# Step size from ScalarE's softplus and one clip, and the first B row spread by TensorE, in a selective-scan and experts kernel

## Chip, cores and metric

The kernel runs on the 8 cores of one Trainium2 chip. The metric is the device time of the slowest core, in microseconds, as the median of several executions.

## What is computed

A selective-scan block and a top-2 mixture of 8 experts, each between layer norms with a residual, on x of 4 x 1024 x 128. The parts that matter here:

```python
u = silu(causal_depthwise_conv(u))                          # 256 channels
dt = (u @ dt_in_w + dt_in_b) @ dt_out_w + dt_out_b + dt_bias  # rank 64
dt = jnp.clip(jax.nn.softplus(dt), 0.001, 0.1)
b = jnp.tanh(u @ b_proj_w + b_proj_b)                       # 16 states
c = jnp.tanh(u @ c_proj_w + c_proj_b)
a = -jnp.exp(a_log)
# per token: h = exp(dt * a) * h + dt * u * b ;  y = sum over states of h * c
y = selective_scan(u, dt, b, c, a, d) * silu(z)
x = x + layernorm(y @ out_proj_w + out_proj_b + residual)
x = x + layernorm(mixture_of_experts(layernorm(x)))
```

## The kernel before

Each core owns 512 tokens of one sequence, with channels on partitions in two halves of 128, and also computes u, dt and B of the 512 tokens before them (`c = BEFORE`, in reverse order). For each of the 16 states it sums what those tokens leave behind: ScalarE makes exp(a * running sum of dt) (`reach`), GpSimd and VectorE multiply dt * u by the B row spread over partitions, and VectorE multiplies and accumulates into `carry`. A B row comes to all partitions by a store to HBM and a broadcast load. Between these states, at the places that `OWN_PIECES` name, the same engines prepare u, dt, B, C and z of the own tokens (`c = OWN`). ScalarE's `reach` of a state goes into one of two pairs of PSUM banks and waits until VectorE has used the state two before it. Then come the scans of the own tokens (384 and 128 at a time) and the experts, interleaved.

Of the kernel before, what the change touches and what calls it, by code (L numbers as in the profile page):

```python
# [8 lines left out]
ALU = mybir.AluOpType  # L9
# [4 lines left out]
P = 128  # L14
T = 512
# [12 lines left out]


def log1p_factors():  # L30

    lo, hi = np.expm1(DT_MIN), np.expm1(DT_MAX)
    nodes = (lo + hi) / 2 + (hi - lo) / 2 * np.cos((np.arange(5) + 0.5) * np.pi / 5)
    quartic = np.polyfit(nodes, np.log1p(nodes) / nodes, 4)
    roots = [r for r in np.roots(quartic) if r.imag > 0]
    out = []
    for r in roots:
        lead = np.sqrt(np.sqrt(quartic[0]))
        out.append((float(lead), float(-lead * r.real), float((lead * r.imag) ** 2)))
    return float(np.log(lo)), float(np.log(hi)), out  # L40
# [19 lines left out]
def mamba_moe(nc, x_before, x_own, first_w, tap_line, tap_rows, rest_w, w1, w2, out, taps, states, n_exp, inner, d_ff):  # L60
# [4 lines left out]
    W = H * T  # L65
# [8 lines left out]
    ln_lo, ln_hi, ((r1, o1, k1), (r2, o2, k2)) = log1p_factors()  # L74
# [20 lines left out]
    with ExitStack() as ctx:  # L95
# [15 lines left out]
        hi_dt = sb("hi_dt", H)  # L111
        lo_dt = sb("lo_dt", H)
        onehot = sb("onehot", states * P, BF16)
        neg_half = sb("neg_half", 2 * TT)
        act_const = sb("act_const", 2)
        no_carry = sb("no_carry", H)
        w1_sb = sb("w1_sb", n_exp * d_ff)
# [17 lines left out]
        sq1, sq2, u2_before = (early[:, k * W:(k + 1) * W] for k in range(3))  # L135
# [8 lines left out]
        e_x = sb("e_x", W)  # L144
# [16 lines left out]
        ud = e_x  # L161
# [10 lines left out]
        def two(name, per_token, tokens=SUB):  # L172
# [48 lines left out]
        u_done, u_tanh, u2_ready, rcb_done, rank_taken, bc_taken, dtx_done, dtx_bound = (  # L221
            sem(n) for n in ("u_done", "u_tanh", "u2_ready", "rcb_done", "rank_taken", "bc_taken", "dtx_done",
                             "dtx_bound"))
        e_exp, e_square, dt_half, dt_ready, later_ready, dtu_first, dtu_ready = (
            sem(n) for n in ("e_exp", "e_square", "dt_half", "dt_ready", "later_ready", "dtu_first", "dtu_ready"))
# [6 lines left out]
        b_stored = [sem(f"b_stored{c}") for c in range(2)]  # L232
        b_spread = [sem(f"b_spread{q}") for q in range(len(GROUPS))]
# [33 lines left out]
        def b_loaded(s):  # L267
            return b_spread[[s < s1 for _, s1 in GROUPS].index(True)]

# [98 lines left out]
        def square_of(c, h):  # L368

            return half(sq1, h) if c == BEFORE else half(GU[OWN], h)  # L370
# [36 lines left out]
        def _(sp):  # L407
# [7 lines left out]
            for c in range(2):  # L415

                sp.wait_ge(bc_taken, c + 1)
                sp.dma_start(b_rows[c], bcT[c][B_AT:B_AT + states, :]).then_inc(b_stored[c], 16)
                if c == OWN:
                    sp.dma_start(c_rows, bcT[OWN][C_AT:C_AT + states, :]).then_inc(c_stored, 16)  # L420
                sp.wait_ge(b_stored[c], 16)
                for q, (s0, s1) in enumerate(GROUPS):
                    if c == OWN:

                        sp.wait_ge(db_pool, s1)
                        sp.wait_ge(db_vector, sum(s < s1 for s in VECTOR_HALF))
                    sp.dma_start(b_bc[:, s0 * T:s1 * T],
                                 b_rows[c:c + 1, s0:s1, :].rearrange("a s t -> a (s t)")
                                 .to_broadcast([P, (s1 - s0) * T])).then_inc(b_spread[q], 16)
                if c == BEFORE:  # L430
                    sp.dma_start(w1_sb[:, :], w1).then_inc(experts_loaded, 16)
                    sp.dma_start(w2_sb[:, :], w2).then_inc(experts_loaded, 16)
# [14 lines left out]
        def _(pool):  # L447
# [33 lines left out]
            gp.memset(act_const[:, 0:1], o1)  # L481
            gp.memset(act_const[:, 1:2], o2)
# [28 lines left out]
            for s in range(states):  # L511
                if s == 11:
                    left_of_c()
                pool.wait_ge(b_loaded(s), 16)
                if s >= RING:

                    pool.wait_ge(share_done, s - RING + 1)
                if s in VECTOR_HALF:
                    pool.wait_ge(dtu_first, 1)
                    last = gp.tensor_tensor(half(big(db, s), 0), half(dtu[BEFORE], 0), b_bc[:, s * T:(s + 1) * T], ALU.mult)  # L520
                else:
                    pool.wait_ge(dtu_ready, 1)
                    last = gp.tensor_tensor(halves(big(db, s)), halves(dtu[BEFORE][:, :]),  # L523
                                            b_bc[:, s * T:(s + 1) * T].unsqueeze(1).to_broadcast([P, H, T]), ALU.mult)
                last.then_inc(db_pool, 1)
# [13 lines left out]
            for n in range(STEPS):  # L539
# [3 lines left out]
                pool.wait_ge(b_loaded(s), 32)  # L543
# [14 lines left out]
        def _(act):  # L558
# [11 lines left out]
            def projections(c):  # L570
                act.wait_ge(rest_loaded, 16)
                act.wait_ge(rcb_done, c + 1)
                if c:
                    act.wait_ge(dtx_done, H * c)
                ac.activation(dtr[0:rank, :], GB[0:rank, :], ACT.Identity,
                              bias=rest("bias_rcb")[0:rank, :]).then_inc(rank_taken, 1)
# [3 lines left out]
            def exp_dt(c, h):  # L580
                act.wait_ge(dtx_bound, H * c + h + 1)
                if c:
                    act.wait_ge(dt_ready, H * (c - 1) + h + 1)
                ac.activation(half(e_x, h), half(GU[c], h), ACT.Exp, bias=rest("bias_dt", h, 1)).then_inc(e_exp, 1)

            def squares_dt(c, h):
                act.wait_ge(e_exp, H * c + h + 1)
                if c:
                    act.wait_ge(dt_ready, H * (c - 1) + h + 1)
                ac.activation(square_of(c, h), half(e_x, h), ACT.Square, scale=r1, bias=act_const[:, 0:1]).then_inc(e_square, 1)  # L590
                ac.activation(half(sq2, h), half(e_x, h), ACT.Square, scale=r2, bias=act_const[:, 1:2]).then_inc(e_square, 1)
# [15 lines left out]
            def skip_u(h):  # L607
# [5 lines left out]
                          (6, high_c),  # L613
                          (7, lambda: exp_dt(OWN, 0)), (7, lambda: exp_dt(OWN, 1)),
                          (9, lambda: squares_dt(OWN, 0)), (9, lambda: squares_dt(OWN, 1)), (12, mid_c),
                          (10, lambda: z_tanh(0)), (13, lambda: z_tanh(1))]
# [28 lines left out]
            exp_dt(BEFORE, 0)  # L645
            squares_dt(BEFORE, 0)
            exp_dt(BEFORE, 1)
            squares_dt(BEFORE, 1)
# [116 lines left out]
        def _(pe):  # L765
# [41 lines left out]
            def project_rcb(c):  # L807
                pe.wait_ge(w_ready, 1)
                if c:
                    pe.wait_ge(bc_taken, c)  # L810
# [3 lines left out]
                last.then_inc(rcb_done, 1)  # L814

# [21 lines left out]
            project_dt(BEFORE)  # L837
            for h in range(H):
                project_u(OWN, h)
            pe.wait_ge(bc_taken, 1)  # L840
# [78 lines left out]
            def expert_in(e):  # L919
                def of(j):  # L920
                    n = n_exp * j + e
                    if n == 0:
                        pe.wait_ge(experts_loaded, 32)
                        pe.wait_ge(e_exp, 2 * H)
# [46 lines left out]
        def _(dve):  # L971
# [61 lines left out]
            def clip_dt(c, h):  # L1033

                dve.wait_ge(dtx_done, H * c + h + 1)
                dve.wait_ge(bias_ready, 2)
                ve.tensor_scalar(half(GU[c], h), half(GU[c], h), hi_dt[:, h:h + 1], lo_dt[:, h:h + 1],
                                 ALU.min, ALU.max).then_inc(dtx_bound, 1)


            def exp_times(c, h):
                dve.wait_ge(e_square, 2 * (H * c + h) + 1)
                ve.scalar_tensor_tensor(square_of(c, h), square_of(c, h), k1, half(e_x, h), ALU.add, ALU.mult).then_inc(dt_half, 1)

            def dt_of(c, h):
                dve.wait_ge(dt_half, H * c + h + 1)
                dve.wait_ge(e_square, 2 * (H * c + h) + 2)
                ve.scalar_tensor_tensor(dt_at(c, h), half(sq2, h), k2, square_of(c, h), ALU.add, ALU.mult).then_inc(dt_ready, 1)

# [38 lines left out]
            dve.wait_ge(bias_ready, 1)  # L1088
            ve.tensor_scalar(lo_dt[:, :], rest("bias_dt"), -1.0, ln_lo, ALU.mult, ALU.add)
            ve.tensor_scalar(hi_dt[:, :], rest("bias_dt"), -1.0, ln_hi, ALU.mult, ALU.add).then_inc(bias_ready, 1)  # L1090
            normalize("x", OWN, TT, lambda t: tile(x0b, t), lambda t: tile(xt[OWN], t)).then_inc(x0_ready, 1)
            def center_out():
# [8 lines left out]
                last.then_inc(out_means, 1)  # L1101
                dve.wait_ge(out_means, 1)
# [4 lines left out]

            center_out()
# [6 lines left out]

            clip_dt(BEFORE, 0)
            clip_dt(BEFORE, 1)
            exp_times(BEFORE, 0)
            dt_of(BEFORE, 0)
            later_of(0)  # L1120
            exp_times(BEFORE, 1)
            ve.tensor_tensor(half(dtu[BEFORE], 0), half(dt, 0), half(u2[BEFORE], 0), ALU.mult).then_inc(dtu_first, 1)
            dt_of(BEFORE, 1)
# [12 lines left out]
            def silu_z(h):  # L1136
# [4 lines left out]
            OWN_PIECES = [(0, lambda: silu_u(OWN, 0)), (1, lambda: silu_u(OWN, 1)), (6, lambda: clip_dt(OWN, 0)),  # L1141
                          (6, lambda: clip_dt(OWN, 1)), (9, lambda: exp_times(OWN, 0)), (9, lambda: exp_times(OWN, 1)),
                          (10, lambda: dt_of(OWN, 0)), (10, lambda: dt_of(OWN, 1)),
                          (10, lambda: silu_z(0)), (13, dtu_own), (13, low_c), (14, lambda: silu_z(1))]
            def product_of_half(s):
# [3 lines left out]
                dve.wait_ge(b_loaded(s), 16)  # L1149
# [260 lines left out]
```

## Time and profile before

| what | value |
|---|---|
| time, median of 3 | 152.73 us (152.62 to 159.05) |
| profiled execution, span of its slowest core | 151.3 us (cores 150.2 to 151.3) |
| mean granted TensorE clock, by core | 0.790 to 0.827 |
| VectorE busy | 130.5 us (86%) |
| TensorE busy | 107.9 us (71%) |
| ScalarE busy | 91.6 us (61%) |
| GpSimd busy | 91.0 us (60%) |

The busy tenths of 40 equal slices of the span, 3.8 us each:

```profile
PE   5889889996695055025494539548999999999960
DVE  2488977989999899999999999998899989487862
ACT  3029549296999977956648575546458973432450
POOL 4307430379999996899999999999503000020042
PEclk9999999998555555555558955999999999999996
```

A digit is the busy share of a slice in tenths; PEclk is TensorE's granted clock in tenths of full speed. DVE is VectorE, ACT ScalarE, POOL GpSimd, PE TensorE. The sum over the states of the other tokens runs from about 30 to 64 us, slices 8 to 17. In the rows, a tile's name is that of its memory: `early` holds the running sum and the squares of the other tokens, `HT`, `G`, `CB` and `Y` are PSUM. The span runs from the first to the last instruction of a core, and the time is taken around it.

### The profile page before, as it was taken

The page shows a single profiled execution, that of the slowest core. Times are in us where ns is not written, and L with a number is a line of the kernel's source. Part 1 is how long each engine was busy: PE and PEld are TensorE (multiplying, and loading weights), DVE is VectorE, ACT ScalarE, POOL GpSimd, SP SyncE. Part 2 cuts the span into 40 slices and gives each one's busy share as a digit, 9 for nine tenths or more (in the row PEclk, how much of TensorE's full clock was granted, in tenths as well). Part 3 has the DMA queues.
Part 4 walks back from the last instruction along what each step waited for, and adds up shares of the span by engine and source line. Part 5 has one row for each costly group of instructions (what it writes and reads, how often), then busy time and mean ns, then how long its engine had stood idle before and what let it go on. Part 6 is the DMA issues. An engine that isn't in the chain of part 4 may idle for free.

```text
span 151.3 us, 2627 instructions; the slowest of 8 cores (150.2 to 151.3 us)
## 1 busy us (share of the span) xinstructions
PE 107.9 (71%) x481; PEld 65.4 (43%) x481; DVE 130.5 (86%) x311; ACT 91.6 (61%) x223; POOL 91.0 (60%) x88
## 2 busy tenths in 40 slices
PE   5889889996695055025494539548999999999960
PEld 1334323331220011004392336536558778879950
DVE  2488977989999899999999999998899989487862
ACT  3029549296999977956648575546458973432450
POOL 4307430379999996899999999999503000020042
PEclk9999999998555555555558955999999999999996
DMA  2830006999993599980000036870000000000002
GB/s 69 189 119 0 2 9 66 153 390 310 271 375 128 127 302 398 260 232 0 0 2 0 0 44 61 64 110 6 2 0 0 0 4 2 0 0 4 0 4 69
DMA packets 6684, 14.27 MB, mean 94 GB/s; under 512 B 470, under 2 KB 4566, under 8 KB 5644
## 3 DMA queue, kind: packets, MB, share of 16 engines
q1 hardware_dynamic: 6668, 14.11, 36.1%
q14 instruction: 12, 0.10, 0.2%
q8 instruction: 4, 0.07, 0.2%
HBM read 13.75 MB, written 0.36 MB: 93 GB/s over the span
## 4 chain that ended last, share of the span: by engine, by line
PE 31%; issue 23%; POOL 20%; DVE 15%; ACT 5%; DMA 2%; POOLq 1%; DVEq 1%; ACTq 0%; SPq 0%
PE HT L933 9%; POOL db L552 8%; PE G L945 7%; POOL db_last L552 4%; DVE db L1164 3%; PE Y L769 3%; PE CB L945 3%; POOL db L523 3%; PE HT L819 2%; PE HT L827 2%; POOL hc L536 2%; DVE hs L1181 2%; POOL db L520 2%; DMA gates<-tap_line 2%; PE G L813 1%
## 5 line engine op out<-in xcount | busy, mean ns | idle before, releaser
L769 PE MATMUL Y<-fw,hc 128*128 128x128 f32 x128 | 24.0, 330 | 12.6 <-POOL hc L536 9.2
L552 POOL TENSOR_TENSOR db<-dtu,b_bc 128x768 f32<-128x768 f32 x16 | 28.9, 1834 | 1.7 <-DVE dtu L1129 1.7
L769 PEld LDWEIGHTS Y<-fw,hc 128*128 128x128 f32 x128 | 19.0, 173 | 17.4 <-issue 16.2
L523 POOL TENSOR_TENSOR db<-dtu,b_bc 128x1024 f32<-128x1024 f32 x8 | 18.8, 2354 | 0.8 <-DMA b_bc<-b_rows 0.8
L933 PE MATMUL HT<-xn1T,w_sb 128*128 128x384 f32 (+1 forms) x64 | 16.5, 383 | 0.1
L1181 DVE TENSOR_TENSOR_SCAN hs<-HT,db 128x770 f32<-128x770 f32 x8 | 14.0, 1751 | 0.3 <-POOL hc L536 0.3
L1181 DVE TENSOR_TENSOR_SCAN hs<-G,db 128x770 f32<-128x770 f32 x8 | 14.0, 1749 | 0.2 <-POOL hc L536 0.2
L520 POOL TENSOR_TENSOR db<-dtu,b_bc 128x512 f32<-128x512 f32 x8 | 10.1, 1267 | 6.7 <-DMA b_bc<-b_rows 6.7
L727 ACT ACTIVATE hT<-HT 128x384 f32<-128x384 f32 x16 | 7.9, 491 | 9.0 <-PE HT L933 8.9
L945 PE MATMUL G<-w_sb,hT 128*128 128x128 f32 x96 | 12.8, 278 | 0.0
L463 POOL TENSOR_TENSOR rs_r<-rs_r,neg_half 128x3 f32<-128x3 f32 (+1 forms) x2 | 1.4, 708 | 18.8 <-DVE rs_r L987 18.8
L675 ACT ACTIVATE Y<-early,rw 128x512 f32<-128x512 f32 x16 | 10.5, 684 | 3.4 <-DVE early L1113 2.9
L750 ACT ACTIVATE carry<-hs 128x2 f32<-128x2 f32 x16 | 3.3, 203 | 14.4 <-DVE hs L1181 14.4
L945 PEld LDWEIGHTS G<-w_sb,hT 128*128 128x128 f32 x96 | 11.6, 191 | 0.1
L1164 DVE SCALAR_TENSOR_TENSOR db<-Y,db 128x512 f32<-128x512 f32 x16 | 10.6, 688 | 0.6 <-ACT Y L675 0.5
L552 POOL TENSOR_TENSOR db_last<-dtu,b_bc 128x256 f32<-128x256 f32 x16 | 11.1, 749 | 0.0
L933 PEld LDWEIGHTS HT<-xn1T,w_sb 128*128 128x128 f32 x64 | 9.6, 191 | 2.4 <-issue 0.3
L662 ACT ACTIVATE HT<-dt,rw 128x384 f32<-128x384 f32 (+1 forms) x22 | 10.5, 510 | 0.0
L848 PE MATMUL G<-xnT,fw 128*128 128x512 f32 x4 | 4.1, 1134 | 7.5 <-DVE zs L1138 7.5
L1181 DVE TENSOR_TENSOR_SCAN hs<-early,db_last 128x258 f32<-128x258 f32 x13 | 9.0, 689 | 0.2
L662 ACT ACTIVATE early<-dt,rw 128x128 f32<-128x128 f32 x26 | 8.8, 390 | 0.0
L662 ACT ACTIVATE G<-dt,rw 128x384 f32<-128x384 f32 x16 | 8.6, 564 | 0.0
(198 smaller groups left out, 260.4 us busy)
## 6 DMA issues: line engine op xcount, KB each, us to landing
b_bc<-b_rows SPq DMA_DIRECT2D x6, 1024.0 KB, 10.0
w_sb<-w SPq DMA_DIRECT2D x2, 1024.0 KB, 19.6
b_bc<-b_rows SPq DMA_DIRECT2D x4, 256.0 KB, 6.0
b_bc<-b_rows SPq DMA_DIRECT2D x2, 512.0 KB, 7.8
trow<-c_rows SPq DMA_DIRECT2D x4, 192.0 KB, 6.7
rw<-rest_w SPq DMA_DIRECT2D x1, 513.5 KB, 6.7
dtu<-c_rows SPq DMA_DIRECT2D x1, 512.0 KB, 10.4
u_own<-c_rows SPq DMA_DIRECT2D x1, 512.0 KB, 15.2
```

The lines of the kernel that those rows point to most:

```text
L520: last = gp.tensor_tensor(half(big(db, s), 0), half(dtu[BEFORE], 0), b_bc[:, s * T:(s + 1) * T], ALU.mult)
L523: last = gp.tensor_tensor(halves(big(db, s)), halves(dtu[BEFORE][:, :]), b_bc[:, s * T:(s + 1) * T].unsqueeze(1).to_broadcast([P, H, T]), ...
L552: gp.tensor_tensor(halves(flat_db(n))[:, :, 1:], of_sub(dtu[OWN], j), part(b_bc[:, s * T:(s + 1) * T], j).unsqueeze(1).to_broadcast([P, H, ...
L662: last = ac.activation(halves(flat_decay(n))[:, h, 1:], part(half(dt, h), j), ACT.Exp, scale=rest("a_log", h * states + s, 1))
L675: ac.activation(reach(s, h), later[:, h * (T + 1):h * (T + 1) + T], ACT.Exp, scale=rest("a_log", h * states + s, 1)).then_inc(reach_done, 1)
L727: ac.activation(hT[n % 2][:, k * SUB[j]:(k + 1) * SUB[j]], hidden(j, e, k), ACT.Relu).then_inc(relu_done, 1)
L769: return mm(dst, src, first("ident"), start=start, stop=stop, is_transpose=True)
L848: mm(z_at[h], first("win", inner + h * P, P), xnT_tokens(OWN), start=True, stop=False)
L933: mm(hidden(j, e, k), w1_sb[:, e * d_ff + k * P:e * d_ff + (k + 1) * P], xn1T[j][:, :], start=True, stop=True).then_inc(w1_done, 1)
L945: last = mm(tile(EO[n % len(EO)], t), tile(hT[n % 2][:, k * SUB[j]:(k + 1) * SUB[j]], t), w2_sb[:, (e * FH + k) * P:(e * FH + k + 1) * P], ...
L1164: last = ve.scalar_tensor_tensor(half(big(db, s), h), reach(s, h), 1.0, half(big(db, s), h), ALU.mult, ALU.mult, accum_out=carry[:, s * H ...
L1181: ve.tensor_tensor_scan(flat_hs(n), flat_decay(n), flat_db(n), 0.0, ALU.mult, ALU.add).then_inc(scan_done, 1)
```

## The change

The step size was clip, exp, two squares on ScalarE and two products on VectorE (a factored quartic for log1p); it is now one softplus on ScalarE and one clip on VectorE behind it. Two one-column activations stand before and after the softplus of the other tokens. The first state's B row of those tokens is spread over partitions by a TensorE matmul and a ScalarE copy, in place of its broadcast load. `rank` of those tokens is copied out of PSUM by VectorE instead of ScalarE. Some `OWN_PIECES` move to other states.

```diff
@@ sync @@
+                    if c == BEFORE and q == 0:
+                        continue
@@ GpSimd and VectorE, B of state s @@
+        def wait_b_before(engine, s):
+            if s < GROUPS[0][1]:
+                engine.wait_ge(b_first_taken, 1)
+            else:
+                engine.wait_ge(b_loaded(s), 16)
+        def wait_b_own(engine, s):
+            engine.wait_ge(b_loaded(s), 16 if s < GROUPS[0][1] else 32)
@@ ScalarE @@
-                ac.activation(dtr[0:rank, :], GB[0:rank, :], ACT.Identity,
-                              bias=rest("bias_rcb")[0:rank, :]).then_inc(rank_taken, 1)
+                if c:
+                    ac.activation(dtr[0:rank, :], GB[0:rank, :], ACT.Identity,
+                                  bias=rest("bias_rcb")[0:rank, :]).then_inc(rank_taken, 1)
...
-            def exp_dt(c, h):
-                act.wait_ge(dtx_bound, H * c + h + 1)
-                ac.activation(half(e_x, h), half(GU[c], h), ACT.Exp, bias=rest("bias_dt", h, 1)).then_inc(e_exp, 1)
-            def squares_dt(c, h):
-                ac.activation(square_of(c, h), half(e_x, h), ACT.Square, scale=r1, bias=act_const[:, 0:1]).then_inc(e_square, 1)
-                ac.activation(half(sq2, h), half(e_x, h), ACT.Square, scale=r2, bias=act_const[:, 1:2]).then_inc(e_square, 1)
+            def soft_dt(c, h):
+                act.wait_ge(dtx_done, H * c + h + 1)
+                ac.activation(soft_of(c, h), half(GU[c], h), ACT.Softplus, bias=rest("bias_dt", h, 1)).then_inc(dt_soft, 1)
...
-                          (6, high_c),
-                          (7, lambda: exp_dt(OWN, 0)), (7, lambda: exp_dt(OWN, 1)),
-                          (9, lambda: squares_dt(OWN, 0)), (9, lambda: squares_dt(OWN, 1)), (12, mid_c),
-                          (10, lambda: z_tanh(0)), (13, lambda: z_tanh(1))]
+                          (9, high_c),
+                          (10, lambda: soft_dt(OWN, 0)), (10, lambda: soft_dt(OWN, 1)), (13, mid_c),
+                          (12, lambda: z_tanh(0)), (14, lambda: z_tanh(1))]
...
-            exp_dt(BEFORE, 0)
-            squares_dt(BEFORE, 0)
-            exp_dt(BEFORE, 1)
-            squares_dt(BEFORE, 1)
+            act.wait_ge(table_loaded, 1)
+            ac.activation(table_turn[:, 0:1], zeros[:, 0:1], ACT.Softplus)
+            for h in range(H):
+                soft_dt(BEFORE, h)
+            ac.activation(table_turn[:, 1:2], zeros[:, 0:1], ACT.Exp)
+            act.wait_ge(b_first, 1)
+            ac.activation(b_bc[:, 0:T], GB[:, :], ACT.Copy).then_inc(b_first_taken, 1)
@@ TensorE @@
+            def spread_b_first():
+                pe.wait_ge(bc_taken, 1)
+                pe.wait_ge(rank_taken, 1)
+                mm(GB[:, :], first("ident", B_AT, 1)[B_AT:B_AT + states, :].to_broadcast([states, P]), bcT[BEFORE][B_AT:B_AT + states, :],
+                   start=True, stop=True).then_inc(b_first, 1)
...
             project_dt(BEFORE)
+            spread_b_first()
             for h in range(H):
                 project_u(OWN, h)
-            pe.wait_ge(bc_taken, 1)
+            pe.wait_ge(b_first_taken, 1)
@@ VectorE @@
-                ve.tensor_scalar(half(GU[c], h), half(GU[c], h), hi_dt[:, h:h + 1], lo_dt[:, h:h + 1],
-                                 ALU.min, ALU.max).then_inc(dtx_bound, 1)
-            def exp_times(c, h):
-                ve.scalar_tensor_tensor(square_of(c, h), square_of(c, h), k1, half(e_x, h), ALU.add, ALU.mult).then_inc(dt_half, 1)
-            def dt_of(c, h):
-                ve.scalar_tensor_tensor(dt_at(c, h), half(sq2, h), k2, square_of(c, h), ALU.add, ALU.mult).then_inc(dt_ready, 1)
+                dve.wait_ge(dt_soft, H * c + h + 1)
+                ve.tensor_scalar(dt_at(c, h), soft_of(c, h), DT_MIN, DT_MAX, ALU.max, ALU.min).then_inc(dt_ready, 1)
...
-            center_out()
+            dve.wait_ge(rcb_done, 1)
+            ve.tensor_scalar(dtr[0:rank, :], GB[0:rank, :], rest("bias_rcb")[0:rank, :], 1.0, ALU.add,
+                             ALU.mult).then_inc(rank_taken, 1)
+            center_out()
+            subtract_out()
             clip_dt(BEFORE, 0)
+            later_of(0)
+            ve.tensor_tensor(half(dtu[BEFORE], 0), half(dt, 0), half(u2[BEFORE], 0), ALU.mult).then_inc(dtu_first, 1)
             clip_dt(BEFORE, 1)
-            exp_times(BEFORE, 0)
-            dt_of(BEFORE, 0)
-            later_of(0)
-            exp_times(BEFORE, 1)
-            ve.tensor_tensor(half(dtu[BEFORE], 0), half(dt, 0), half(u2[BEFORE], 0), ALU.mult).then_inc(dtu_first, 1)
-            dt_of(BEFORE, 1)
...
-            OWN_PIECES = [(0, lambda: silu_u(OWN, 0)), (1, lambda: silu_u(OWN, 1)), (6, lambda: clip_dt(OWN, 0)),
-                          (6, lambda: clip_dt(OWN, 1)), (9, lambda: exp_times(OWN, 0)), (9, lambda: exp_times(OWN, 1)),
-                          (10, lambda: dt_of(OWN, 0)), (10, lambda: dt_of(OWN, 1)),
-                          (10, lambda: silu_z(0)), (13, dtu_own), (13, low_c), (14, lambda: silu_z(1))]
+            OWN_PIECES = [(0, lambda: silu_u(OWN, 0)), (1, lambda: silu_u(OWN, 1)), (11, lambda: clip_dt(OWN, 0)), (11, lambda: clip_dt(OWN, 1)),
+                          (11, lambda: silu_z(0)), (13, dtu_own), (13, low_c), (14, lambda: silu_z(1))]
```

## Rows read from the trace of the kernel before

**Rows 1.** Timeline of VectorE: start us, us, engine, line, operation, count.

```profile
30.66 0.68 DVE L1164 SCALAR_TENSOR_TENSOR db<-Y,db 128x512 f32<-128x512 f32 x1
...
49.77 1.29 DVE L1043 SCALAR_TENSOR_TENSOR HT<-HT,e_x 128x512 f32<-128x512 f32 x2
...
52.82 1.28 DVE L1048 SCALAR_TENSOR_TENSOR dt<-early,HT 128x512 f32<-128x512 f32 x2
...
64.56 1.76 DVE L1181 TENSOR_TENSOR_SCAN hs<-HT,db 128x770 f32<-128x770 f32 x1
```

**Rows 2.** ScalarE's groups by line: busy us, mean ns, then idle before.

```profile
L622 ACT ACT_TABLE_LOAD x1 | 1.3, 1283 | 1.7 <-POOL zeros L477 1.7
L584 ACT ACTIVATE e_x<-HT,rw 128x512 f32<-128x512 f32 x2 | 1.3, 684 | 0.0
```

**Rows 3.** Timelines of TensorE and GpSimd, last own u projection and first own products.

```profile
30.55 1.12 PE L804 MATMUL HT<-trow,cbias 5*128 5x512 f32 x2
...
60.97 5.71 POOL L552 TENSOR_TENSOR db<-dtu,b_bc 128x768 f32<-128x768 f32 x3 [1.67 <-DVE dtu L1129]
```

More of the change, by code:

```diff
@@ L27 @@
 B_AT, C_AT, MID_AT, C_PARTS = 64, 80, 96, 3
[L30 to L40, printed above, removed]
 def columns(taps, states, n_exp, inner, d_model):
@@ L73, in mamba_moe @@
     (first_at, first_n), (rest_at, rest_n) = columns(taps, states, n_exp, inner, d_model)
-    ln_lo, ln_hi, ((r1, o1, k1), (r2, o2, k2)) = log1p_factors()
     VECTOR_HALF = tuple(range(0, states, 2))
@@ L110, in mamba_moe @@
         cbias = sb("cbias", inner, rows=taps + 1)
-        hi_dt = sb("hi_dt", H)
-        lo_dt = sb("lo_dt", H)
         onehot = sb("onehot", states * P, BF16)
         neg_half = sb("neg_half", 2 * TT)
-        act_const = sb("act_const", 2)
         no_carry = sb("no_carry", H)
+        table_turn = sb("table_turn", 2)
         w1_sb = sb("w1_sb", n_exp * d_ff)
@@ L134, in mamba_moe @@
         early = sb("early", states * RUN[1])
-        sq1, sq2, u2_before = (early[:, k * W:(k + 1) * W] for k in range(3))
+        soft, u2_before = early[:, 0:W], early[:, 2 * W:3 * W]
         later = early[:, 3 * W:3 * W + H * (T + 1)]
@@ L143, in mamba_moe @@
         th = sb("th", W)
-        e_x = sb("e_x", W)
+        ud = sb("ud", W)
         dt = sb("dt", W)
@@ L160, in mamba_moe @@
         wu = zs2[:, 0:taps * inner]
-        ud = e_x
         hs = sb("hs", HS * RUN[0])
@@ L220, in mamba_moe @@
             sem(n) for n in ("xn_ready", "x0_ready", "x0b_ready", "xnT_done", "xnT_taken", "halo_ready"))
-        u_done, u_tanh, u2_ready, rcb_done, rank_taken, bc_taken, dtx_done, dtx_bound = (
+        u_done, u_tanh, u2_ready, rcb_done, rank_taken, bc_taken, dtx_done, dt_soft = (
             sem(n) for n in ("u_done", "u_tanh", "u2_ready", "rcb_done", "rank_taken", "bc_taken", "dtx_done",
-                             "dtx_bound"))
-        e_exp, e_square, dt_half, dt_ready, later_ready, dtu_first, dtu_ready = (
-            sem(n) for n in ("e_exp", "e_square", "dt_half", "dt_ready", "later_ready", "dtu_first", "dtu_ready"))
+                             "dt_soft"))
+        dt_ready, later_ready, dtu_first, dtu_ready = (
+            sem(n) for n in ("dt_ready", "later_ready", "dtu_first", "dtu_ready"))
         shift_ready = sem("shift_ready")
@@ L232, in mamba_moe @@
         b_stored = [sem(f"b_stored{c}") for c in range(2)]
+        b_first, b_first_taken = sem("b_first"), sem("b_first_taken")
         b_spread = [sem(f"b_spread{q}") for q in range(len(GROUPS))]
@@ L366, in projected, with soft_of @@
             return Y_TILES[t][:, inner:inner + d_model]
-        def square_of(c, h):
-            return half(sq1, h) if c == BEFORE else half(GU[OWN], h)
+        def soft_of(c, h):
+            return half(soft, h) if c == BEFORE else half(GU[OWN], h)
         def dt_at(c, h):
@@ L480, in _ @@
             gp.memset(bcT[OWN][0:rank, :], 0.0)
-            gp.memset(act_const[:, 0:1], o1)
-            gp.memset(act_const[:, 1:2], o2)
             gp.memset(u_plain[:, T:T + HALO], 0.0)
@@ L513, in _ @@
                     left_of_c()
-                pool.wait_ge(b_loaded(s), 16)
+                wait_b_before(pool, s)
                 if s >= RING:
@@ L542, in _ @@
                     times_c(n - SLOTS)
-                pool.wait_ge(b_loaded(s), 32)
+                wait_b_own(pool, s)
                 if n < SLOTS:
@@ L574, in projections @@
                     act.wait_ge(dtx_done, H * c)
-                ac.activation(dtr[0:rank, :], GB[0:rank, :], ACT.Identity,
-                              bias=rest("bias_rcb")[0:rank, :]).then_inc(rank_taken, 1)
+                if c:
+                    ac.activation(dtr[0:rank, :], GB[0:rank, :], ACT.Identity,
+                                  bias=rest("bias_rcb")[0:rank, :]).then_inc(rank_taken, 1)
                 ac.activation(bcT[c][B_AT:P, :], GB[B_AT:P, :], ACT.Tanh,
                               bias=rest("bias_rcb")[B_AT:P, :]).then_inc(bc_taken, 1)
-            def exp_dt(c, h):
-                act.wait_ge(dtx_bound, H * c + h + 1)
-                if c:
-                    act.wait_ge(dt_ready, H * (c - 1) + h + 1)
-                ac.activation(half(e_x, h), half(GU[c], h), ACT.Exp, bias=rest("bias_dt", h, 1)).then_inc(e_exp, 1)
-            def squares_dt(c, h):
-                act.wait_ge(e_exp, H * c + h + 1)
-                if c:
-                    act.wait_ge(dt_ready, H * (c - 1) + h + 1)
-                ac.activation(square_of(c, h), half(e_x, h), ACT.Square, scale=r1, bias=act_const[:, 0:1]).then_inc(e_square, 1)
-                ac.activation(half(sq2, h), half(e_x, h), ACT.Square, scale=r2, bias=act_const[:, 1:2]).then_inc(e_square, 1)
+            def soft_dt(c, h):
+                act.wait_ge(dtx_done, H * c + h + 1)
+                ac.activation(soft_of(c, h), half(GU[c], h), ACT.Softplus, bias=rest("bias_dt", h, 1)).then_inc(dt_soft, 1)
             def high_c():
@@ L809, in project_rcb @@
                 if c:
-                    pe.wait_ge(bc_taken, c)
+                    pe.wait_ge(b_first_taken, c)
+                    pe.wait_ge(rank_taken, c)
                 for h in range(H):
@@ L923, in of @@
                         pe.wait_ge(experts_loaded, 32)
-                        pe.wait_ge(e_exp, 2 * H)
+                        pe.wait_ge(dt_soft, 2 * H)
                     pe.wait_ge(xn1T_taken, j + 1)
@@ L1033, in clip_dt @@
             def clip_dt(c, h):
-                dve.wait_ge(dtx_done, H * c + h + 1)
-                dve.wait_ge(bias_ready, 2)
-                ve.tensor_scalar(half(GU[c], h), half(GU[c], h), hi_dt[:, h:h + 1], lo_dt[:, h:h + 1],
-                                 ALU.min, ALU.max).then_inc(dtx_bound, 1)
-            def exp_times(c, h):
-                dve.wait_ge(e_square, 2 * (H * c + h) + 1)
-                ve.scalar_tensor_tensor(square_of(c, h), square_of(c, h), k1, half(e_x, h), ALU.add, ALU.mult).then_inc(dt_half, 1)
-            def dt_of(c, h):
-                dve.wait_ge(dt_half, H * c + h + 1)
-                dve.wait_ge(e_square, 2 * (H * c + h) + 2)
-                ve.scalar_tensor_tensor(dt_at(c, h), half(sq2, h), k2, square_of(c, h), ALU.add, ALU.mult).then_inc(dt_ready, 1)
+                dve.wait_ge(dt_soft, H * c + h + 1)
+                ve.tensor_scalar(dt_at(c, h), soft_of(c, h), DT_MIN, DT_MAX, ALU.max, ALU.min).then_inc(dt_ready, 1)
             def stats_x(c):
@@ L1087, in _ @@
             ve.tensor_tensor(rest("bias_dt"), rest("bias_dt"), rest("bias_dt2"), ALU.add).then_inc(bias_ready, 1)
-            dve.wait_ge(bias_ready, 1)
-            ve.tensor_scalar(lo_dt[:, :], rest("bias_dt"), -1.0, ln_lo, ALU.mult, ALU.add)
-            ve.tensor_scalar(hi_dt[:, :], rest("bias_dt"), -1.0, ln_hi, ALU.mult, ALU.add).then_inc(bias_ready, 1)
             normalize("x", OWN, TT, lambda t: tile(x0b, t), lambda t: tile(xt[OWN], t)).then_inc(x0_ready, 1)
@@ L1101, in center_out, with subtract_out @@
                 last.then_inc(out_means, 1)
+            def subtract_out():
+                rows = [rest("wout", h * d_model, d_model) for h in range(H)] + [rest("bout")]
                 dve.wait_ge(out_means, 1)
@@ L1148, in product_of_half @@
                     dve.wait_ge(share_done, s - RING + 1)
-                dve.wait_ge(b_loaded(s), 16)
+                wait_b_before(dve, s)
                 ve.tensor_tensor(half(big(db, s), 1), DTU1, b_bc[:, s * T:(s + 1) * T], ALU.mult).then_inc(db_vector, 1)
```

## The prediction

> The change acts on the stage in which the other half's end state is summed. There VectorE has hardly a gap from 30.66 us to the first scan at 64.56 us [rows 1], and what follows is paced by it and by GpSimd, whose products for the own tokens start at 60.97, released by VectorE's dtu [rows 3]. So I count by how much dtu and the first scan move forward.
>
> Ahead of the loop, the chain clip, exponential, squares and two products shrinks to softplus and clip, and the first B row no longer waits for a DMA. The loop could start about 3.3 us sooner. But the u projection of the own tokens ends at 31.67 [rows 3], and the new matmul, of about 1.1 us, goes ahead of it: its tanh and product hold the third state near 34.0 instead of 36.1, so about 2.1 us remain.
>
> Inside the loop VectorE loses 1.29 and 1.28 us of products and keeps the clip [rows 1]. ScalarE loses four squares, but a table load takes 1.28 us and softplus sits in a table of its own: two loads and two evaluations (1.3 us, taking the exponential's duration) stand between states 10 and 11 as one block of 3.8 us [rows 2]. ScalarE is at most two states ahead, so VectorE waits about 2.8 us. Sum: 2.1 early, 2.6 of products and 0.5 of an old stall, less 2.8, is 2.4. The second z tanh, moved behind state 14, still depends on a z projection ending near 58.7 and holds the last state to about 61.5; that leaves 1.9 us for both dtu and the first scan. Later stages should pass it on: 152.7 - 1.9 = 150.8.
>
> The strongest way to the other side: the own projection or the DMA of the second B row eats the whole early start, and the block of table loads, followed by z tanh, decays and the last state in one queue on ScalarE, stalls VectorE for more than the products save, which gives about 153.6 us.
>
> I predict 150.8 us, range 148.9 to 152.9; faster by over 2% 0.20, within 2% 0.73, slower by over 2% 0.07.

## The result, and the profile after

The changed kernel took 154.91 us (median of 5, 154.28 to 161.01) against 152.73 us before: ratio 1.0112, 95% interval 1.0057 to 1.0168. A repeat on another chip gave 1.0176 (1.0071 to 1.0282). The change makes the kernel slower, by one to two per cent; 150.8 us was forecast.

The first view of the profile after is the list of cores (span, mean granted TensorE clock). In some executions of most versions, this one among them, the clock of several cores goes to 0.81 and stays there; below, only cores that it spares are read (here 6 and 7, and up to 30 us also 0 to 3), only times of spared executions are given, and the ratios leave out the others, with no ratio where too few were spared.

```profile
core 6: 149.0 us, clock 0.789
core 7: 152.9 us, clock 0.807
```

One core is 1.7 us faster than the same core before (150.7 us), the other 2.4 us slower (150.5 us before). The time is that of the slowest core, so what parts the two is the question. VectorE on core 6 (timeline: start us, us, engine, line, operation; in brackets the idle time before it and what ended it), which answers to [rows 1]:

```profile
27.43 0.68 DVE L1145 SCALAR_TENSOR_TENSOR db<-Y,db 128x512 f32<-128x512 f32 x1
...
51.13 0.69 DVE L1145 SCALAR_TENSOR_TENSOR db<-CB,db 128x512 f32<-128x512 f32 x1 [3.19 <-ACT CB L664]
...
62.31 1.76 DVE L1162 TENSOR_TENSOR_SCAN hs<-HT,db 128x770 f32<-128x770 f32 x1
```

The same core in the kernel before:

```profile
30.10 0.68 DVE L1164 SCALAR_TENSOR_TENSOR db<-Y,db 128x512 f32<-128x512 f32 x1
...
63.99 1.76 DVE L1181 TENSOR_TENSOR_SCAN hs<-HT,db 128x770 f32<-128x770 f32 x1
```

The loop starts 2.7 us sooner (27.43 against 30.10), and the first scan 1.7 us sooner (62.31 against 63.99). Between them lies a stall of 3.19 us at state 11, and ScalarE's timeline on the same core shows its source, in answer to [rows 2]:

```profile
46.49 1.28 ACT L578 ACT_TABLE_LOAD   x1
47.78 1.24 ACT L578 ACTIVATE HT<-HT,rw 128x512 f32<-128x512 f32 x2
49.04 1.28 ACT L664 ACT_TABLE_LOAD   x1
50.34 0.69 ACT L664 ACTIVATE CB<-early,rw 128x512 f32<-128x512 f32 x1
```

GpSimd's first own products on core 6, which answer to the second of [rows 3]:

```profile
58.72 12.78 POOL L547 TENSOR_TENSOR db<-dtu,b_bc 128x768 f32<-128x768 f32 x7 [2.80 <-DVE dtu L1112]
```

They started at 60.40 on this core before, 1.7 us later. Up to here core 6 is near the forecast. Now TensorE's timeline, first on core 6:

```profile
18.57 0.59 PE L768 MATMUL Y<-zeros 128*128 128x512 bf16 x2
19.74 1.95 PE L815 MATMUL G<-dtr,rw 64*128 64x512 f32 x4 [0.57 <-DVE dtr L1099]
21.62 1.12 PE L809 MATMUL G<-bcT,fw 16*128 16x512 f32 x2
22.67 3.70 PE L791 MATMUL HT<-xnT,zs 128*128 128x512 f32 x8
...
30.98 1.12 PE L793 MATMUL HT<-trow,cbias 5*128 5x512 f32 x2
```

and on core 7, the same instructions:

```profile
19.78 1.95 PE L815 MATMUL G<-dtr,rw 64*128 64x512 f32 x4 [0.57 <-DVE dtr L1099]
21.66 1.53 PE L809 MATMUL G<-bcT,fw 16*128 16x512 f32 x2
23.13 6.64 PE L791 MATMUL HT<-xnT,zs 128*128 128x512 f32 x8
...
34.38 1.12 PE L793 MATMUL HT<-trow,cbias 5*128 5x512 f32 x2
```

The two cores are within 0.05 us of each other up to the 16-row matmul, and then eight matmuls take 6.64 us in place of 3.70. The view by stretches says why (stretch, its us, PE busy us and count, granted clock, DMA share, GB/s), core 6 and then core 7:

```profile
22.00:24.00 2.00, 2.00 (x5) 1.00 0.54 148
24.00:26.00 2.00, 2.00 (x6) 1.00 0.99 294
26.00:28.00 2.00, 2.00 (x5) 1.00 1.08 311
```

```profile
22.00:24.00 2.00, 2.00 (x3) 0.56 0.15 35
24.00:26.00 2.00, 2.00 (x4) 0.50 0.87 73
26.00:28.00 2.00, 2.00 (x4) 0.50 0.92 192
28.00:30.00 2.00, 2.00 (x4) 0.73 1.13 410
```

On core 7 the granted clock fell from 2.4 to 1.2 GHz in the middle of the new matmul. The own u projection ends 3.4 us later than on core 6, VectorE waits 3.9 us in two parts for the tanh behind it, and the first scan starts at 65.71. In the kernel before no core shows that fall: its clock is whole (2.4 GHz) on all eight from 8 to 34 us. Core 6 of it, with no matmul between the dt projection and the own u projection:

```profile
19.80 1.95 PE L819 MATMUL G<-dtr,rw 64*128 64x512 f32 x4 [0.49 <-ACT dtr L575]
```

From the first scan to the end each version takes the same (149.0 - 62.31 = 86.7 us on core 6; 151.3 - 64.56 = 86.7 before, [rows 1]; 87.2 on core 7).

### The profile page after: what moved, and what is told of

Read it like the earlier page. It is cut to its first block, busy times and chain, and to the rows that moved or that the text cites. A ratio compares the mean times of both kernels' runs of the same rounds, so it can differ in the third digit from the quotient of the medians.

```text
span 159.5 us, 2598 instructions; the slowest of 8 cores (149.0 to 159.5 us)
## 1 busy us (share of the span) xinstructions
PE 117.7 (74%) x483; PEld 74.6 (47%) x483; DVE 126.6 (79%) x302; ACT 92.0 (58%) x221; POOL 91.5 (57%) x86
## 3 DMA queue, kind: packets, MB, share of 16 engines
q1 hardware_dynamic: 6524, 13.85, 30.8%
## 4 chain that ended last, share of the span: by engine, by line
PE 43%; issue 18%; ACT 12%; POOL 11%; DVE 11%; DMA 2%; POOLq 1%; ACTq 0%; DVEq 0%
PE HT L930 11%; POOL db L547 8%; PE G L942 8%; PE HT L791 6%; PE Y L758 4%; ACT Y L664 4%; PE CB L942 3%; PE HT L768 2%; DVE hs L1162 2%; ACT G L664 2%; DVE db L1145 2%; POOL hc L531 2%; DMA xt<-x_before 2%; PE HT L793 2%; PE G L803 1%
## 5 line engine op out<-in xcount | busy, mean ns | idle before, releaser
L758 PE MATMUL Y<-fw,hc 128*128 128x128 f32 x128 | 26.9, 361 | 13.1 <-POOL hc L531 9.7
L758 PEld LDWEIGHTS Y<-fw,hc 128*128 128x128 f32 x128 | 21.9, 190 | 17.8 <-issue 17.5
L930 PE MATMUL HT<-xn1T,w_sb 128*128 128x384 f32 (+1 forms) x64 | 19.7, 441 | 0.4 <-ACT xn1T L687 0.4
L942 PE MATMUL G<-w_sb,hT 128*128 128x128 f32 x96 | 14.7, 308 | 0.0
L942 PEld LDWEIGHTS G<-w_sb,hT 128*128 128x128 f32 x96 | 13.8, 223 | 0.2 <-issue 0.2
L930 PEld LDWEIGHTS HT<-xn1T,w_sb 128*128 128x128 f32 x64 | 11.3, 223 | 3.4 <-issue 3.4
L791 PE MATMUL HT<-xnT,zs 128*128 128x512 f32 x16 | 9.0, 713 | 0.0
```

Of the source, the lines that this page charges most:

```text
L758: return mm(dst, src, first("ident"), start=start, stop=stop, is_transpose=True)
L791: mm(half(GU[c], h), wu[:, k * inner + h * P:k * inner + (h + 1) * P], xnT[c][:, at:at + T], start=k == 0, stop=False)
L930: mm(hidden(j, e, k), w1_sb[:, e * d_ff + k * P:e * d_ff + (k + 1) * P], xn1T[j][:, :], start=True, stop=True).then_inc(w1_done, 1)
L942: last = mm(tile(EO[n % len(EO)], t), tile(hT[n % 2][:, k * SUB[j]:(k + 1) * SUB[j]], t), w2_sb[:, (e * FH + k) * P:(e * FH + k + 1) * P], ...
```

## The experiments

Theory A: the 16-row matmul, with TensorE's wait for the rank row ahead of it, makes the clock fall. Rivals: B, it is the wait alone; C, the table loads cost the time; D, the fall was chance, and the loss lies in the first 10 us. "The fall" means a granted clock of 0.50 somewhere between 20 and 30 us.

**The spread over 128 rows.** The identity's column in full, and the B tile with its first 64 rows cleared:

```diff
-                mm(GB[:, :], first("ident", B_AT, 1)[B_AT:B_AT + states, :].to_broadcast([states, P]), bcT[BEFORE][B_AT:B_AT + states, :],
+                pe.wait_ge(zeroed, 1)
+                mm(GB[:, :], first("ident", B_AT, 1).to_broadcast([P, P]), bcT[BEFORE][:, :],
```

> The changed kernel, with the first B row spread by a matmul over all 128 rows (the column of the identity in full, and the B tile with its first 64 rows cleared) in place of 16 rows; the product is the same. Theory A (the granted clock falls from 2.4 to 1.2 GHz at 22 to 23 us on some cores because TensorE does too little just before, and the 16-row matmul is what is too little): no core shows half clock between 22 and 30 us, and the kernel takes about 151.0 us. Theory B (the fall comes from TensorE's wait for the rank row and the later start of the own projection, not from the rows of this matmul): some cores still fall to 0.5 there and it takes 154.5 to 155. Theory C (the clock has nothing to do with it; the table loads on ScalarE cost the time): 154.5 to 155 whether the clock falls or not.

Core 7 of it, TensorE's timeline and one stretch:

```profile
21.82 1.95 PE L817 MATMUL G<-dtr,rw 64*128 64x512 f32 x4 [0.57 <-DVE dtr L1101]
23.70 1.12 PE L811 MATMUL G<-bcT,fw 128*128 128x512 f32 x2
24.66 3.60 PE L792 MATMUL HT<-xnT,zs 128*128 128x512 f32 x8
```

```profile
24.00:26.00 2.00, 2.00 (x6) 1.00 0.26 16
```

The clock is whole from 8 to 30 us on all eight cores, with the same wait of 0.57 us: against B. The profiled execution took 153.26 us (cores 148.5 to 151.7), another 152.78. That is 1.7 to 2.1 us less than the changed kernel's median, but not the 151 expected: three cores (1, 3 and 7) start the rank copy (VectorE's, of the rank rows out of PSUM) about 2 us late, at 20.4 to 20.9 in place of 18.6, and two more (2 and 4) 1 us late. There is no ratio for it.

**Four fillers ahead of the dt projection, the 16 rows kept.** Fillers are matmuls on zeros that only keep TensorE busy.

```diff
-            keep_clock(2, half(Y, 1))
+            keep_clock(4, half(Y, 1))
             project_dt(BEFORE)
```

> The changed kernel with four filler matmuls in place of two ahead of the dt projection of the other tokens; they fill the 0.6 us in which TensorE waits for the rank row, and the 16-row matmul stays. Theory B (the idle time before the fall is what matters): no core at half clock between 22 and 30 us, about 151.0 us. Theory A (the 16-row matmul): the fall stays on some cores, 154 to 155 us; if both idle time and rows count, it is seen on fewer cores. Theory C (table loads): 154.5 to 155 with the clock whole.

TensorE's timeline on core 7: the wait is gone, the 16-row matmul follows as before.

```profile
18.43 1.03 PE L768 MATMUL Y<-zeros 128*128 128x512 bf16 x4
19.59 1.95 PE L815 MATMUL G<-dtr,rw 64*128 64x512 f32 x4
21.47 1.12 PE L809 MATMUL G<-bcT,fw 16*128 16x512 f32 x2
22.52 3.70 PE L791 MATMUL HT<-xnT,zs 128*128 128x512 f32 x8
```

No core shows the fall. The profiled execution took 153.25 us (cores 148.9 to 151.7), another, of which there is no profile, 154.15; about 151 was expected. Core 4 is at half clock earlier, behind an idle time of 2.06 us that ends with the load of the first weights, and it starts the rank copy at 21.12:

```profile
10.00:12.00 2.00, 2.00 (x5) 0.50 0.06 23
```

So the wait with a 128-row matmul behind it doesn't bring the fall (the run above), nor the 16-row matmul without the wait (this run, in one profile). It takes both.

**The first B row by its load again** (spread matmul and copy taken out, all else as changed).

```diff
-            spread_b_first()
```

> The changed kernel with the first B row of the other tokens brought by its broadcast load as before; the spread matmul and its ScalarE copy are gone, softplus, clip, rank by VectorE and the new places stay. Theory A: no core at half clock between 22 and 30 us; the own projection ends at 31 and the first scan starts near 62.5 to 63, total 151.0 to 151.8. Theory B: the fall stays on some cores and the time is 154 to 155. Theory C (the table loads between states 10 and 11): 154.5 to 155 with the clock whole.

No core shows the fall. The four cores that start on time take 148.0 to 148.7 us, the best of any version with softplus (the own projection is not pushed back by 1.1 us). The other four take 151.9 to 153.4, and the execution 155.15 (another took 153.87): their rank copy starts at 20.6 to 21.4, and then GpSimd waits for the B row too, as its timelines on core 0 (on time) and core 1 (late) show:

```profile
25.19 1.26 POOL L513 TENSOR_TENSOR db<-dtu,b_bc 128x512 f32<-128x512 f32 x1 [2.34 <-DVE dtu L1101]
```

```profile
29.63 1.27 POOL L513 TENSOR_TENSOR db<-dtu,b_bc 128x512 f32<-128x512 f32 x1 [4.85 <-DMA b_bc<-b_rows]
```

On the cores on time the loop starts 8.6 us after the rank copy, exactly as with the spread matmul (27.43 - 18.85 = 8.6 on core 6 of the changed kernel): there the matmul gains nothing. On the late ones the loop starts 9.9 to 10.3 us after it. So without the matmul the fall is gone, but the late start costs more, and the expected 151 to 151.8 was missed.

**The changed kernel again, and the kernel before again**, on one chip with the next.

> The changed kernel once more, nothing altered, as the partner of the next two on one chip. Theory A+B (TensorE does too little between 18.6 and 22.7 us: the wait for the rank row and the 16-row matmul together; either more rows or two more fillers was enough to keep the clock): some of the eight cores are at half clock between 22 and 28 us, and only those reach the first scan 41 us or more after the first bar (the start of the rank copy plus 44.5 us or more), the others at plus 43.5. Theory D (the fall in the first profile was chance or belonged to the disturbed die, and the loss is in the first 10 us: the load of the tap line lands at 6.1 instead of 4.3 us and its matmuls run at half clock, which moves everything behind by 2 us): the clock is whole from 22 to 30 us and the cores differ only by how late the rank copy starts (18.7 to 21).

> The kernel before, nothing altered, for a profile on the same chip. Theory D, if the change has a part in it: the tap line lands by 5.2 us on all cores, as in the first profile of before; if it lands at 6 or later on some, that lateness is not of the change. Theory A+B: the clock is whole from 22 to 30 us on all cores either way, and the first accumulation to the first scan takes 33.9 us.

In this profile of the changed kernel (155.84 us) the fall is there on cores 4 to 7, and only they need 45.1 to 46.8 us from the rank copy to the first scan; the others need 43.5 to 43.8. But the late start is there too, on cores 1, 3, 5 and 6. Core 0 has neither, core 6 has both (TensorE's timeline of core 6, its first 10 us and the fall):

```profile
core 0: 148.9 us, clock 0.837
core 6: 154.3 us, clock 0.811
```

```profile
6.26 3.75 PE L823 MATMUL HT<-gates,c_rest 128*128 128x512 f32 x4 [1.81 <-DMA gates<-tap_line]
9.80 0.98 PE L758 MATMUL G<-fw,zf 128*128 128x128 f32 x4
...
23.60 1.50 PE L809 MATMUL G<-bcT,fw 16*128 16x512 f32 x2
25.03 6.67 PE L791 MATMUL HT<-xnT,zs 128*128 128x512 f32 x8
```

The sum comes out: 148.9, plus 2.0 us of later rank copy (20.83 against 18.83), plus 3.4 us from there to the first scan (46.83 against 43.46) is 154.3. The kernel before again has a whole clock and 33.9 us from the first accumulation to the first scan on all eight cores, and its tap line has landed by 5.02 us on each (5.14 in its first profile, on core 5):

```profile
5.14 3.75 PE L827 MATMUL HT<-gates,c_rest 128*128 128x512 f32 x4 [0.69 <-DMA gates<-tap_line]
```

So A holds and C is out as the main cause, and what D says of late loads in the first 10 us is true besides.

**The spread matmul alone, put into the kernel before** (16 rows, the copy by ScalarE after the squares).

```diff
+            spread_b_first()
             for h in range(H):
                 project_u(OWN, h)
```

> One part of the change alone: the kernel before, with the first B row of the other tokens spread by the 16-row matmul and a ScalarE copy in place of its load; exponential, squares, products and the rank copy by ScalarE stay. The loop can start up to 1.7 us sooner (its load was the last to come, by 1.4 us before the first accumulation). Theory A (the 16-row matmul alone is enough for the fall): half clock on some cores between 22 and 28 us, and the time at or above the kernel before, 152.5 to 155. Theory A+B (both the matmul and the later rank row are needed): no fall, 151.5 to 152.7.

Of the four cores that can be read (4 to 7) three show the fall: the clock goes to half within 20 to 26 us. Core 7:

```profile
20.00:22.00 2.00, 2.00 (x6) 0.99 0.06 16
22.00:24.00 2.00, 2.00 (x4) 0.50 0.51 109
24.00:26.00 2.00, 2.00 (x3) 0.50 1.02 338
```

It needs 35.6 us from the first accumulation to the first scan, the other three the 33.9 of the kernel before. Its wait for the rank row is 0.49 us, as it always was, so with that old wait the added matmul is enough for a fall, and the slightly later rank row (0.57) isn't needed. On the two other cores with a fall it was shorter and cost this kernel nothing. The loop did not start sooner (29.7 to 30.8), 11.1 us after the rank copy as before: GpSimd's first products wait for dtu, not for the B row. No ratio is given for it.

**One table: tanh in place of softplus**, with the 128-row spread. The step size is another (clipped as before).

```diff
-                ac.activation(soft_of(c, h), half(GU[c], h), ACT.Softplus, bias=rest("bias_dt", h, 1)).then_inc(dt_soft, 1)
+                ac.activation(soft_of(c, h), half(GU[c], h), ACT.Tanh, bias=rest("bias_dt", h, 1)).then_inc(dt_soft, 1)
```

> The changed kernel with the 128-row spread, and tanh in place of softplus (also in the one-column activation), so that one table serves everything; the step size is another (clipped as before), all instructions and places stay but the four table loads. Theory C's price for the loads: VectorE's wait at state 11 falls from 3.2 us to below 1.5, and the stretch from the first accumulation to the first scan from 34.8 to 32.5 to 33.5 us. Theory E (the second table also delays the first loads): the tap line lands by 5.2 us on all cores and the slowest core is at 148 to 149; else it still lands near 6 on some cores and the slowest core is at 150 to 151.

150.64 us, ratio 0.9875 (0.9816 to 0.9934). VectorE at state 11 waits for GpSimd now, not for ScalarE (timeline, core 7):

```profile
48.68 0.69 DVE L1147 SCALAR_TENSOR_TENSOR db<-CB,db 128x512 f32<-128x512 f32 x1 [1.26 <-POOL db L519]
```

The tap line lands by 4.86 us on all eight cores, which take 147.0 to 148.5 us. No core shows the fall.

**The old addresses**, with softplus and the 128-row spread: the small tiles that the change removed are allocated again.

```diff
+        hi_dt = sb("hi_dt", H)
+        lo_dt = sb("lo_dt", H)
```

> The changed kernel with the 128-row spread, and with the removed small tiles allocated again without use, so that all large tiles lie in SBUF where they lay before (64 bytes higher). Softplus stays. Theory F (the addresses bring the late tap line): it lands by 5.2 us on all cores, slowest core 149.5, time 151. Theory E (it is the second table) or G (it is chance or the placement of the whole program): it lands at 5.6 to 6.7 on some cores, slowest core 150.5 to 152, time 152.5 to 153.3. In either case the clock is whole from 22 to 30 us.

152.13 us, ratio 0.9961 (0.9931 to 0.9991). The clock is whole; the tap line still lands late on three cores (5.42, 5.78 and 5.79 us), so the addresses aren't the cause of the lateness. Whether they have a part in it stays open: with the same 128 rows and the new addresses it landed at up to 6.24 us, on another chip. The slowest core, 150.0 us, lies between what was expected with and without late loads. Against the kernel with tanh, core 7 of each (both on time) differs from the first accumulation to the first scan by 34.70 - 33.42 = 1.3 us, the price of the two table loads in the loop; on the other cores with tanh that stretch is 33.4 to 34.3 us, a price of 0.5 to 1.3.

## Why the prediction was wrong

The main cause of the measured outcome: the added 16-row matmul that spreads the first B row lets TensorE's granted clock fall from 2.4 to 1.2 GHz at 21 to 25 us on about half of the cores, and the own u projection behind it then takes up to 3.4 us longer. In the two profiles of the changed kernel it fell on 7 of the 14 cores with an otherwise whole clock. It fell on 3 of 4 with that matmul alone added to the kernel before, and, between 20 and 30 us, on none of 56 cores in the other profiles: 16 of the kernel before, 8 with the B row loaded again, 24 with the spread over 128 rows, 8 with two more fillers (matmuls that only keep TensorE busy) in TensorE's wait ahead of it. The eight cores of an execution may fall together, and the last 8 and the 8 with the load come from one profile each, so the two comparisons that weigh most are 16 rows against 128 rows and the kernel before with and without the matmul. With the spread over 128 rows, and nothing else changed but idle small tiles that restore the old addresses, the kernel took 152.13 us, 0.9961 of the kernel before (0.9931 to 0.9991), where the changed one stood at 1.0112 and 1.0176. With 128 rows and the addresses of the changed kernel it took 153.26 and 152.78 us. The slowest core took 150.0 to 151.7 us in these nine executions with softplus and 128 rows, and 152.7 to 154.7 with 16 rows. Merely taking the matmul out doesn't mend the time: with the B row loaded again the clock stays whole, but the kernel took 155.15 and 153.87 us, through the second loss told below.

Point by point:

- *The loop could start about 3.3 us sooner.* It starts 2.7 us sooner, compared on one core (27.43 against 30.10). Mostly right, but the spread matmul has no part in it: with the B row loaded again the loop starts as soon after the rank copy (of the dt projection's input out of PSUM, ahead of the loop), 8.6 us, on the four cores whose first loads are in time. It has a part only on late cores, where the loop then starts 9.9 to 10.3 us after the copy.
- *The own projection, pushed back by a matmul of 1.1 us, holds the third state near 34.0 and leaves 2.1 us.* This is the step that failed. The matmul was priced by its own 1.1 us, and the projection by its duration before, 4.7 us a half. Both hold on a core whose clock stays whole (third state at 33.56, 35.50 on that core before). On the others eight of the projection's matmuls take 5.1 to 6.7 us in place of 3.7, and the first scan comes 1.7 to 3.4 us later than on a core with a whole clock (65.71 against 62.31 in one execution). A time is the slowest of eight cores, and the fall was on three or four of them in both profiled executions. The page before showed 9 in every slice of the clock up to 34 us, and the forecast took that as given for a changed stream of matmuls.
- *Two table loads and two softplus stand as a block of 3.8 us and VectorE waits about 2.8.* The block is 3.85 us (46.49 to 50.34), the wait 3.19. With tanh in place of softplus, which needs no other table, the stretch up to the first scan is 0.5 to 1.3 us shorter, by core. The Trainium skill, "ScalarE: Activation LUTs", section "What ACT_TABLE_LOAD costs", gives about 2.66 us for a switch, load and drain; here a load takes 1.28 us, begins 0.02 us after the activation ahead of it ends, and the next activation starts within 0.02 us behind it, so the trace does not bear out the drain.
- *Products saved, 2.6 us, and 1.9 us for dtu (dt * u of the own tokens) and the first scan in the end.* Right where the clock holds: the first scan comes 1.7 us sooner there (62.31 against 63.99) and the core ends 1.7 us sooner (149.0 against 150.7).
- *Later stages pass it on.* Right within 0.5 us: 86.7 us from the first scan to the end before and on the faster core after, 87.2 on the one with the fall.
- *The strongest way to the other side* was a late own projection together with the block, 153.6 us. It named the place but not the mechanism, and the range ended at 152.9, below the 154.91 measured.

A second loss was not foreseen at all. In the kernels with softplus the first small load, of the convolution's taps, lands at 5.4 to 6.7 us on three or four of the eight cores; in the kernel before, with the spread matmul alone, or with tanh in place of softplus, by 5.2 us on all. TensorE is idle meanwhile. Where its four matmuls on that line then took 1.95 us, most cores were still in time; where they took 3.4 to 3.75, all behind them came 1.0 to 2.6 us late. Why they take the longer time is not shown: the granted clock reads 1.00 there. In the first profile of the changed kernel four cores had the load late (5.6 to 6.1 us), and none of them lost time by it. In the second the slowest core had both losses: 148.9 us of a core with neither, 2.0 us of a later rank copy and 3.4 us of the fall make 154.3. What links a second table to the first loads stays open; that small tiles moved the addresses by 64 bytes was tried and isn't the cause (with the old addresses the load still came at 5.8 us on two cores). That it goes with softplus rests on one run without it, beside three profiles of kernels that never had it. How the loss divides between the two causes is known only roughly: 1.5 to 2% of the time parts 16 rows from 128 rows, measured on different chips and with the addresses changed too.

## What to carry to other kernels

In a chain that rests on TensorE's clock, price a new small matmul by what it may do to the clock of those behind it, and look at every core: a fall on some of them can be in every time, and a profile of one core can miss it. If a matmul of few rows is wanted there, give it all the rows or put fillers into the wait ahead of it; on a core with neither loss either costs next to nothing (148.5 and 148.9 us against 149.0). First ask whether the matmul is wanted at all: here it shortened a wait only on cores that were late for another reason. One function from a second table, put into a loop that ScalarE runs two steps ahead, costs two loads at once and stalls the reader for the part that the lead doesn't cover (3.19 us here).

## What the hardware showed that was not expected

- TensorE was busy for the same 11.43 us of the 12 from 18 to 30 us on core 6 and core 7, yet the granted clock stayed at 2.4 GHz on one and fell to 1.2 on the other. Ahead of a fall the engine had run two fillers, waited 0.5 to 0.6 us, run 64-row matmuls (1.95 us) and begun or ended the 16-row ones; with 128 rows in the last it did not fall. It strikes some cores and not others, and others in the next execution. The Trainium skill, "TensorE: Matmul & The Clock Gate", Part 1, "The HAM clock gate", says that the window of the monitor behind the gate is free-running and does not reset when a kernel starts. The scatter over cores fits that, but no run here shows the monitor itself.
- Two softplus of 128 x 512 take 1.24 us, two tanh in the same place 1.24: here softplus costs no more than tanh, only its table does.
- The kernels with a second activation table had the first 4 KB load land at up to 6.7 us on three or four of their eight cores, against 5.14 at the latest in those without.
